# A fused Mamba block and gated FFN on one Trainium2 core: z's products and SiLU, the conv taps, the last FFN product and the second norm at other half steps

## The chip, the cores and the metric

The kernel runs on one NeuronCore of a Trainium2 chip. Its engines are TensorE (PE; its weight loads PEld), VectorE (DVE), ScalarE (ACT), GpSimd (POOL) and SyncE (SP), which only issues DMAs here. The metric is the device time of one execution in microseconds (us), the median of several runs; lower is better.

## The reference

x is (2, 2048, 256) in float32. Two layers with a LayerNorm before and after, each added to its input:

```python
# Mamba block, of LN(x)
h = x * rsqrt(mean(x * x) + EPS) * norm_w
u, z = split(h @ in_proj_w.T)                    # 512 channels each
uc = silu(conv_b + sum(up[:, k:k + L] * conv_w[:, k] for k in range(4)))
dt, Bm, Cm = split(uc @ x_proj_w.T)              # 16 states
dt = softplus(dt @ dt_proj_w.T + dt_proj_b)
h_t = exp(dt * A) * h_(t-1) + dt * Bm * uc ;  y_t = sum_n h_t * C_t
out = ((y + uc * D) * silu(z)) @ out_proj_w.T + x
x1 = x + LN(out)
# FFN, of LN(x1)
g = silu(v @ w1.T * s1) * (v @ w2.T * s2)
g = gelu(g @ h1.T * sh1) ;  g = gelu(g @ h2.T * sh2)
result = x1 + LN(g @ w3.T * s3)
```

The FFN's weights hold -1, 0 and 1.

## The kernel before

The 4096 tokens are 16 chunks of 256. Channels lie on the partitions: a tile of 128 x 256 is 128 channels of one chunk. The program is a software pipeline written out by hand: `body(c, ...)` runs once per chunk, and in it four stages of four different chunks stand side by side: **scan** (the 16 states of chunk c), **head** (norm, in_proj, conv, x_proj and dt of chunk c + 1), **tail** (out_proj, x1, the first two FFN layers of chunk c - 1) and **end** (second hidden layer, last product w3 and the output of chunk c - 2). A body has 32 *half steps* (`hs`), two per state. In each half step every engine does its part of the scan first or last and, by `if hs == ...`, its part of the other stages. Each engine has an own instruction list in program order; they meet only at semaphores, which `Steps` names (`head_act.at(h, "u0")` is the count that the named event of chunk h brings). So an instruction that waits holds up all that its engine has behind it. Bodies 0 and 1 have no end stage, body 15 has no head.

The scan, per half step: ScalarE makes the decay (`dA`, exp, two of 128 x 255, L1304); VectorE runs the recurrence over 128 x 512 (L1723, it needs the decay and, in even half steps, GpSimd's product `S`, L591); TensorE transposes four tiles (L809, `turn`); VectorE adds the transposed state, times C, into `acc` (L1737, `gather`). GpSimd's product for a state waits for the transpose that last read its slot of `S`.

What the change touches, all in the same bodies:
- x1's norm: VectorE's statistics (half step 8), GpSimd's nine small operations `normal` (8, L573 to L576), ScalarE's `normed` into `o` (10, L1336), TensorE's four transposes (12, L1006), a rounded copy `xf_hi` on ScalarE (14) and the rest `xf_lo` on VectorE (15, L1783). The FFN's first layers `a` (w1) and `b` (w2) need both halves; ScalarE reads the `a` (16 and 17, L1465), SiLU them at 18 (L1432), VectorE multiplies by `b` (19 to 21, L1814).
- head: TensorE makes z (10, 11) and u (12, 13) from `w_in`, all into the two banks `hP`; VectorE copies z out (12, L1747) before u may take the banks; ScalarE copies u (13, 14, L1378), then applies the last tap and the bias in place for all four tiles (`cbase`, L1384); VectorE adds the other three taps (15 to 17, L1757); ScalarE takes the SiLU of uc and of z at 18 (L1437, L1440) with a table load before and after.
- end: ScalarE's GELU in two halves at 11 (L1497), roundings `hi2` at 12 and 13 (L1503), GpSimd's low halves at 12 and 13 (L661), w3's 32 products at 14 (L969, L970), ScalarE's copy at 15 (L1523), statistics on VectorE at 17.

The FFN's banks are the two `fP`, taken in turn in the order of the list `USES`; `last_reader` names the event that frees one. Matmuls of float32 pass over the array more than once, so four of the program show as eight in the trace; the FFN's are of the rounded type (fp32r) with a high and a low half. If some weight were not exact in that type, each FFN product would take weights streamed by DMA (`stream`); with this reference's data that branch is not run.

## Time and profile before

| | us |
|---|---|
| median of 3 runs | 1510.74 (1508.67 to 1510.95) |
| the profiled execution | 1509.34 |
| its span, first to last instruction | 1507.6 |
| busy: TensorE, VectorE | 1310.3, 1308.9 |
| busy: ScalarE, GpSimd | 1199.0, 1135.0 |
| mean granted TensorE clock | 0.929 of 2.4 GHz |

The span lies inside the time of the execution, 1.7 us around it. Busy shares are means over a pipeline in which every engine waits for others at some place of each body; where time goes is read from the waits, from the chain that ended last and from the timelines of one body.

### The profile page before, as it was taken

The numbers are of one execution on the slowest core, as the hardware profiler recorded it, in microseconds if no ns is written. First come the engines' busy times: TensorE is split into PE (matmuls) and PEld (weight loads), VectorE is DVE, ScalarE is ACT, GpSimd is POOL, SyncE is SP. The second block draws the span as 40 slices with busy tenths as digits, with TensorE's granted clock in tenths as the row PEclk, the third lists the DMA queues.
The fourth block names the chain that finished last, engine by engine and source line by source line (L and its number), as shares of the span: only waits on it lengthen the run. The fifth ranks groups of instructions, "written<-read, shape, count | busy, mean of one in ns | idle before, by whom it ended". The sixth has DMA issues, their size and how long they took to land.

```text
span 1507.6 us, 27022 instructions
## 1 busy us (share of the span) xinstructions
PE 1310.3 (87%) x9264; PEld 1191.4 (79%) x9264; DVE 1308.9 (87%) x1993; ACT 1199.0 (80%) x2605; POOL 1135.0 (75%) x1351
## 2 busy tenths in 40 slices
PE   6565799898989989898998989899998989898897
PEld 4243689797978979797888879788887979787797
DVE  6999998998989899898989889898989989897842
ACT  6555688888888889888888888888888888887753
POOL 4646678878878787887878888787888888777620
PEclk8576799999999999999999999999999999998999
DMA  7400111111101111110111111011111111010000
GB/s 275 145 22 23 42 29 32 41 34 37 37 23 44 31 44 34 37 38 20 44 37 38 37 38 38 20 41 36 38 37 37 38 29 39 23 45 23 30 4 17
DMA packets 39169, 63.21 MB, mean 42 GB/s; under 512 B 5249, under 2 KB 19457, under 8 KB 38929
## 3 DMA queue, kind: packets, MB, share of 16 engines
q10 hardware_dynamic: 18944, 33.83, 7.3%
q1 hardware_dynamic: 19984, 26.02, 5.4%
q8 instruction: 170, 2.79, 0.8%
q14 instruction: 71, 0.57, 0.1%
HBM read 55.38 MB, written 4.46 MB: 40 GB/s over the span
## 4 chain that ended last, share of the span: by engine, by line
PE 30%; DVE 29%; ACT 27%; issue 9%; POOL 3%; DMA 1%; SPq 0%; ACTq 0%; DVEq 0%; POOLq 0%
DVE S L1723 10%; DVE acc L1737 7%; PE fP L785 6%; PE fP L786 6%; ACT dA L1304 5%; PE sT L809 4%; DVE hP L1757 4%; PE fP L773 3%; ACT Rw L1497 2%; PE hP L773 2%; PE hP L952 2%; ACT Rw L1432 2%; POOL Glo L661 2%; DVE fP L1792 2%; ACT hP L1384 2%
## 5 line engine op out<-in xcount | busy, mean ns | idle before, releaser
L591 POOL TENSOR_TENSOR S<-X,Bs 128x1024 f32<-128x1024 f32 x255 | 609.8, 2391 | 153.3 <-PE sT L809 117.5
L1723 DVE TENSOR_TENSOR_SCAN S<-dA,S 128x512 f32<-128x512 f32 x512 | 620.4, 1212 | 55.9 <-POOL S L594 26.3
L1304 ACT ACTIVATE dA<-delta,A 128x255 f32<-128x255 f32 x1024 | 444.2, 468 | 214.1 <-DVE S L1723 213.6
L809 PE MATMUL sT<-ident,S 128*128 128x128 f32 x2048 | 323.9, 285 | 82.1 <-DVE acc L1737 78.1
L785 PE MATMUL fP<-Ghi,w_h 128*128 128x256 f32 x1512 | 381.0, 291 | 0.4 <-ACT Rw L1491 0.4
L786 PE MATMUL fP<-Glo,w_h 128*128 128x256 f32 x1512 | 364.2, 280 | 0.0
L1737 DVE SCALAR_TENSOR_TENSOR acc<-sT,CT,acc 128x512 f32<-128x512 f32 x480 | 347.2, 726 | 14.9 <-PE sT L809 14.9
L809 PEld LDWEIGHTS sT<-ident,S 128*128 128x128 f32 x2048 | 244.9, 146 | 124.6 <-DVE S L1723 62.2
L785 PEld LDWEIGHTS fP<-Ghi,w_h 128*128 128x128 f32 x1512 | 284.8, 188 | 6.3 <-ACT Rw L1491 4.3
L786 PEld LDWEIGHTS fP<-Glo,w_h 128*128 128x128 f32 x1512 | 284.9, 188 | 0.0
L661 POOL TENSOR_TENSOR Glo<-Rw,Ghi 128x1024 fp32r<-128x1024 f32 x86 | 203.3, 2371 | 74.4 <-ACT Ghi L1503 52.0
L785 PE MATMUL fP<-xf_hi,w 128*128 128x256 f32 x480 | 139.7, 322 | 28.5 <-DVE Rw L1814 15.3
L785 PEld LDWEIGHTS fP<-xf_hi,w 128*128 128x128 f32 x480 | 104.0, 217 | 38.4 <-DVE Rw L1814 19.2
L786 PE MATMUL fP<-xf_lo,w 128*128 128x256 f32 x480 | 133.7, 309 | 0.0
L773 PE MATMUL hP<-e_sp,w_in 128*128 128x256 f32 x496 | 122.5, 392 | 4.7 <-DVE z L1747 3.3
L773 PEld LDWEIGHTS hP<-e_sp,w_in 128*128 128x128 f32 x496 | 93.0, 197 | 16.5 <-DVE z L1747 3.6
L786 PEld LDWEIGHTS fP<-xf_lo,w 128*128 128x128 f32 x480 | 105.0, 219 | 0.0
L1491 ACT ACTIVATE Rw<-fP,col 128x256 f32<-128x256 f32 x202 | 92.7, 459 | 5.0 <-PE fP L786 3.9
L1757 DVE SCALAR_TENSOR_TENSOR hP<-u_ext,col,hP 128x256 f32<-128x256 f32 x180 | 74.3, 480 | 24.1 <-ACT hP L1384 24.1
L969 PE MATMUL fP<-w,Ghi 128*128 128x256 f32 x224 | 61.8, 311 | 25.7 <-POOL Glo L661 25.7
L969 PEld LDWEIGHTS fP<-w,Ghi 128*128 128x128 f32 x224 | 46.8, 209 | 32.1 <-POOL Glo L661 32.1
L594 POOL TENSOR_TENSOR S<-S,carried 128x4 f32<-128x4 f32 x255 | 56.8, 223 | 20.0
(280 smaller groups left out, 2425.2 us busy)
## 6 DMA issues: line engine op xcount, KB each, us to landing
Bs<-b_rows ACTq DMA_DIRECT2D x128, 256.0 KB, 3.2
xh<-in_x SPq DMA_DIRECT2D x16, 256.0 KB, 2.8
xt<-in_x SPq DMA_DIRECT2D x16, 256.0 KB, 3.2
out<-x SPq DMA_DIRECT2D x15, 256.0 KB, 2.2
Rw<-in_w SPq DMA_DIRECT2D x4, 512.0 KB, 4.4
Rw<-in_h SPq DMA_DIRECT2D x4, 512.0 KB, 6.0
delta<-in_h SPq DMA_DIRECT2D x3, 512.0 KB, 4.4
X<-in_h SPq DMA_DIRECT2D x3, 512.0 KB, 7.2
```

What stands on the lines that cost most here:

```text
L591: pool.tensor_tensor(s[:, :, :], X[par][:, :, :], row[:, None, :].broadcast_to([P, DT, T]), ALU.mult).then_inc(scan_pool.sem, 1)
L661: return pool.tensor_tensor(Glo[:, rows, :], Rw[:, rows, :], Ghi[:, rows, :].bitcast(F32), ALU.subtract)
L773: mm = pe.matmul(dst, lhs(i), rhs(i), start=(i == 0), stop=(i == k - 1))
L785: pe.matmul(dst, w[:, i, cols_], hi[:, i, :], start=(j == 0), stop=False)
L786: mm = pe.matmul(dst, w[:, i, cols_], lo[:, i, :], start=False, stop=(j == last))
L809: mm = pe.transpose(sT[t][:, d * P:(d + 1) * P], S[slot(third, n)][:, d, t * P:(t + 1) * P], ident[:, :])
L969: pe.matmul(dst, Ghi[:, k, tok], w_3[:, k, :], start=(k == 0), stop=False)
L1304: a = act.activation(dA[half][:, i, 1:], delta[par][:, d, 1:], ACT.Exp, scale=A[:, d * N + n:d * N + n + 1])
L1491: act.activation(Rw[:, m, :], bank[:, 0, :], ACT.Copy, scale=scale).then_inc(steps.sem, 1)
L1723: a = dve.tensor_tensor_scan(pair, dA[half][:, :, :].rearrange("p d t -> p (d t)"), pair, 0.0, ALU.mult, ALU.add)
L1737: a = dve.scalar_tensor_tensor(y, sT[t][:, :], w, y, ALU.mult, ALU.add)
L1757: a = dve.scalar_tensor_tensor(u, u_ext[:, d, k:k + T], c_("conv_w", d * CONV + k), u, ALU.mult, ALU.add)
```

## The change

- TensorE makes u at half steps 12 and 13 and z at 17 and 18, z into the ring `fP` (two more uses, `z0` and `z1`, between the `a` and the `b`). At 18 z1 stands ahead of the first `b` products.
- VectorE no longer copies z. ScalarE takes z's SiLU straight from the bank, at 18, ahead of the other SiLUs.
- The base is made in two pairs, each behind its copy of u, all in 14; the taps move to 16, 17 and 18, `xf_lo` to 16.
- w3's product moves from 14 to 15, with the high halves ahead of the low ones for the first 128 tokens; its readers move one half step later too. The first `a` and `b` products move from 15, 16, 17 to 16, 17, 18.
- GpSimd: x1's factors from 8 to 9; both low halves `lo2` at 13, behind the scan's product.
- ScalarE: x1's norm from 10 to 11, between the two GELUs (behind the last scaled product); the rounding `hi1_1` from 0 to 1.
- In half step 3 TensorE takes the high products of `h2_0` and `h2_1` together, ahead of the out product.

The core of the diff (left out: the streamed branch, the semaphores' lists, the shift of each reader by one):

```diff
         USES = (["yT0", "yT1", "out"] + [f"h2_{m}" for m in range(2, HM)] + ["xfT", "w3"] + [f"a{i}" for i in range(HM // 2)]
-                + [f"b{i}" for i in B_ORDER] + [f"h1_{m}" for m in range(HM)])
+                + ["z0", "z1"] + [f"b{i}" for i in B_ORDER] + [f"h1_{m}" for m in range(HM)])
...
@@ gpsimd
-                if hs in (5, 8):
+                if hs in (5, 9):
...
-                if hs in (12, 13):
-                    low_part(end_act, g, f"hi2_{hs - 12}", hs - 12).then_inc(end_pool.sem, 1)
+                if hs == 13:
+                    for half in range(2):
+                        low_part(end_act, g, f"hi2_{half}", half).then_inc(end_pool.sem, 1)
...
@@ tensor
-                if 10 <= hs < 14:
-                    q = hs - 10
+                if hs in (12, 13):
+                    q = hs - 12
...
+                if hs in (17, 18):
+                    q = hs - 17
...
+                        steps, chunk, name = last_reader(h - 1, f"z{q}")
+                        pe.wait_ge(steps.sem, steps.at(chunk, name))
+                    for d in range(2):
+                        m = DT + 2 * q + d
+                        mm = products(bank_z(h, hp, q)[:, d, :], lambda k: w_in[:, k, m * P:(m + 1) * P],
                                       lambda k: hT[:, k, :], KM)
                     mm.then_inc(head_pe.sem, 1)
...
                 for t in range(TT):
...
+                    for half in range(2):
+                        pe.wait_ge(end_act.sem, end_act.at(g, f"hi2_{half}"))
+                        for k in range(half * HM // 2, (half + 1) * HM // 2):
+                            pe.matmul(bank[:, t, :], Ghi[:, k, toks[t]], w_3[:, k, :], start=(k == 0), stop=False)
+                    for half in range(2):
+                        pe.wait_ge(end_pool.sem, end_pool.at(g, f"lo2_{half}"))
+                        for k in range(half * HM // 2, (half + 1) * HM // 2):
+                            mm = pe.matmul(bank[:, t, :], Glo[:, k, toks[t]], w_3[:, k, :],
+                                           start=False, stop=(k == HM - 1))
                 mm.then_inc(end_pe.sem, 1)
...
-                parts = {15: (0, (0, 1)), 16: (0, (2, 3)), 17: (1, B_ORDER[:2]), 20: (1, B_ORDER[2:])}
+                parts = {16: (0, (0, 1)), 17: (0, (2, 3)), 18: (1, B_ORDER[:2]), 20: (1, B_ORDER[2:])}
...
-                if hs == 14:
+                if hs == 15:
...
+                    if head and hs == 18:
+                        head_step(c + 1, 1 - par, hs)
                     if tail and hs != 3:
                         tail_step(c - 1, 1 - par, hs)
-                    if head:
+                    if head and hs != 18:
                         head_step(c + 1, 1 - par, hs)
...
@@ scalar
                 if hs == 14:
-
-                    act.wait_ge(head_act.sem, head_act.at(h, "u1"))
-                    for d in range(DT):
-                        u = hP[(d // 2 + 1) % 2][:, d % 2, :]
-                        a = act.activation(u, u, ACT.Identity,
-                                           scale=c_("conv_w", d * CONV + CONV - 1), bias=c_("conv_b", d))
-                    a.then_inc(head_act.sem, 1)
+                    for q in range(2):
+                        act.wait_ge(head_pe.sem, head_pe.at(h, f"u{q}"))
+                        act.copy(u_ext[:, 2 * q:2 * q + 2, CONV - 1:], hP[1 - q][:, :, :]).then_inc(head_act.sem, 1)
+                        act.wait_ge(head_act.sem, head_act.at(h, f"u{q}"))
+                        for d in (2 * q, 2 * q + 1):
...
+                        a.then_inc(head_act.sem, 1)
...
             def silus(h, hp, f, fp, head, tail):
 
+                if head:
+                    staging_free(h, 6)
+                    act.wait_ge(tail_pe.sem, tail_pe.at(h - 2, "out"))
+                    for q in range(2):
+                        act.wait_ge(head_pe.sem, head_pe.at(h, f"z{q}"))
+                        act.activation(z[hp][:, 2 * q:2 * q + 2, :], bank_z(h, hp, q)[:, :, :],
+                                       ACT.Silu).then_inc(head_act.sem, 1)
...
-                    act.wait_ge(head_vec.sem, head_vec.at(h, "z1"))
-                    act.activation(z[hp][:, :, :], z[hp][:, :, :], ACT.Silu).then_inc(head_act.sem, 1)
...
-                if hs == 10:
-                    act.wait_ge(tail_ln.sem, tail_ln.at(f, "x_nmr"))
-                    normed(o, x1[fp], tsm, 6).then_inc(tail_act.sem, 1)
...
                 if hs == 11:
+                    xf_norm(g + 1, 1 - gp)
                     gelu(g, end_act, f"h2_{HM - 1}", 1)
...
@@ vector
-                if hs == 12:
-                    if h == 1:
-                        dve.wait_ge(stage_marked, max(s for s in range(S_COUNT) if STAGE_BUF[s] == 6) + 1)
-                    dve.wait_ge(tail_pe.sem, tail_pe.at(h - 2, "out"))
-                    for q in range(2):
-                        dve.wait_ge(head_pe.sem, head_pe.at(h, f"z{q}"))
-                        dve.tensor_scalar(z[hp][:, 2 * q:2 * q + 2, :], hP[(q + 1) % 2][:, :, :], 1.0, None,
-                                          ALU.mult).then_inc(head_vec.sem, 1)
-                if hs in (15, 16, 17):
-                    k = hs - 15
-                    if k == 0:
-                        dve.wait_ge(head_act.sem, head_act.at(h, "cbase"))
-                    else:
+                if hs in (16, 17, 18):
+                    k = hs - 16
+                    if k > 0:
                         dve.wait_ge(head_vec.sem, head_vec.at(h, f"tap{k - 1}"))
                     for d in range(DT):
+                        if k == 0 and d % 2 == 0:
+                            dve.wait_ge(head_act.sem, head_act.at(h, f"base{d // 2}"))
```

TensorE's order in a body with all four stages, half steps 10 to 14, before: behind the branch's end come z0, the transposes of the scan (`sT<-ident,S`), z1, then x1's transposes (`fP<-ident,o`), u0 and u1.

```order
L1043 UNCONDITIONAL_BRANCH
L773 MATMUL hP<-e_sp,w_in 128x256 x4
L809 MATMUL sT<-ident,S 128x128 x4
L773 MATMUL hP<-e_sp,w_in 128x256 x4
L809 MATMUL sT<-ident,S 128x128 x4
L1006 MATMUL fP<-ident,o 128x128 x4
L773 MATMUL hP<-e_sp,w_in 128x256 x4
L809 MATMUL sT<-ident,S 128x128 x4
L773 MATMUL hP<-e_sp,w_in 128x256 x4
L809 MATMUL sT<-ident,S 128x128 x4
L1046 COMPARE_AND_BRANCH
```

And with the change, up to the branch that holds w3 (the change's file has other line numbers):

```order
L1073 UNCONDITIONAL_BRANCH
L816 MATMUL sT<-ident,S 128x128 x8
L1036 MATMUL fP<-ident,o 128x128 x4
L780 MATMUL hP<-e_sp,w_in 128x256 x4
L816 MATMUL sT<-ident,S 128x128 x4
L780 MATMUL hP<-e_sp,w_in 128x256 x4
L816 MATMUL sT<-ident,S 128x128 x8
L1076 COMPARE_AND_BRANCH
```

The first two groups of products are gone from there, and two of the scan's transposes stand together ahead of x1's; the last of the scan's transposes of half step 15 now comes ahead of w3's branch.

GpSimd's order in half steps 9 to 15 before, from the last of x1's small operations (`tsm`) on: product (`S<-X,Bs`) and its small addition for three states, with both low halves (`Glo`) between the second and the third.

```order
L576 TENSOR_TENSOR tsm<-tsm 128x2
L605 TENSOR_TENSOR carried<-zeros 128x32
L591 TENSOR_TENSOR S<-X,Bs 128x1024
L594 TENSOR_TENSOR S<-S,carried 128x4
L591 TENSOR_TENSOR S<-X,Bs 128x1024
L594 TENSOR_TENSOR S<-S,carried 128x4
L661 TENSOR_TENSOR Glo<-Rw,Ghi 128x1024 x2
L591 TENSOR_TENSOR S<-X,Bs 128x1024
L594 TENSOR_TENSOR S<-S,carried 128x4
```

With the change, from the last of x1's small operations, which now has the first of these products ahead of it:

```order
L584 TENSOR_TENSOR tsm<-tsm 128x2
L599 TENSOR_TENSOR S<-X,Bs 128x1024
L602 TENSOR_TENSOR S<-S,carried 128x4
L599 TENSOR_TENSOR S<-X,Bs 128x1024
L602 TENSOR_TENSOR S<-S,carried 128x4
L669 TENSOR_TENSOR Glo<-Rw,Ghi 128x1024 x2
L599 TENSOR_TENSOR S<-X,Bs 128x1024
```

The low halves now stand behind the product of half step 13, not ahead of it.

## Rows read from the trace of the kernel before

**Rows 1.** Page, part 1; a stretch: busy us of each engine, granted clock, DMA.

```profile
PE 1310.3 (87%) x9264; PEld 1191.4 (79%) x9264; DVE 1308.9 (87%) x1993; ACT 1199.0 (80%) x2605; POOL 1135.0 (75%) x1351
...
774.10:860.60 86.50, 78.73 (x575) 72.93 (x574) 78.10 (x121) 74.07 (x162) 71.53 (x84) 0.96 0.12 36
```

**Rows 2.** Waits, in total: us, times, longest.

```profile
DVE hP L1757 <- ACT hP L1384: 24.1, 15, 1.7
...
PE fP L969 <- POOL Glo L661: 25.7, 28, 4.0
```

**Rows 3.** Timeline of VectorE, body 7: start us, us, instruction, [idle before it].

```profile
681.70 1.22 DVE L1723 TENSOR_TENSOR_SCAN S<-dA,S 128x512 f32<-128x512 f32 x1 [1.36 <-POOL S L594]
...
684.30 0.68 DVE L1747 TENSOR_SCALAR z<-hP 128x512 f32<-128x512 f32 x1
...
685.97 1.21 DVE L1723 TENSOR_TENSOR_SCAN S<-dA,S 128x512 f32<-128x512 f32 x1
...
694.61 1.66 DVE L1757 SCALAR_TENSOR_TENSOR hP<-u_ext,col,hP 128x256 f32<-128x256 f32 x4 [1.72 <-ACT hP L1384]
...
698.45 0.75 DVE L1737 SCALAR_TENSOR_TENSOR acc<-sT,CT,acc 128x512 f32<-128x512 f32 x1 [1.06 <-PE sT L809]
...
709.48 1.66 DVE L1814 SCALAR_TENSOR_TENSOR Rw<-fP,col,Rw 128x256 f32<-128x256 f32 x4 [0.90 <-ACT Rw L1432]
...
714.52 1.22 DVE L1723 TENSOR_TENSOR_SCAN S<-dA,S 128x512 f32<-128x512 f32 x1 [0.84 <-ACT dA L1304]
...
771.94 0.68 DVE L1747 TENSOR_SCALAR z<-hP 128x512 f32<-128x512 f32 x1
```

**Rows 4.** Chain of waits, same stretch: start us, us, what.

```profile
679.52 1.08 ACT o L1336 x2
...
688.62 1.75 POOL Glo L661
...
693.95 0.21 PE fP L970
...
709.88 0.48 DVE Rw L1814
```

**Rows 5.** Timeline of ScalarE, same body.

```profile
686.71 0.87 ACT L1304 ACTIVATE dA<-delta,A 128x255 f32<-128x255 f32 x2
...
699.45 1.73 ACT L1465 ACTIVATE Rw<-fP,col 128x256 f32<-128x256 f32 x4
...
707.09 1.28 ACT L1432 ACT_TABLE_LOAD   x1
708.38 2.00 ACT L1432 ACTIVATE Rw<-Rw 128x1024 f32<-128x1024 f32 x2
710.29 1.06 ACT L1437 ACTIVATE uc<-hP 128x512 f32<-128x512 f32 x2
```

**Rows 6.** Timeline of GpSimd, same body.

```profile
678.98 2.41 POOL L591 TENSOR_TENSOR S<-X,Bs 128x1024 f32<-128x1024 f32 x1
...
688.62 4.70 POOL L661 TENSOR_TENSOR Glo<-Rw,Ghi 128x1024 fp32r<-128x1024 f32 x2 [2.29 <-ACT Ghi L1503]
```

**Rows 7.** Timeline of TensorE: bodies 0 and 7; stretches of 1.7 us with granted clock.

```profile
82.87 3.44 PE L773 MATMUL hP<-e_sp,w_in 128*128 128x256 f32 x8 [3.33 <-DVE z L1747]
...
681.27 1.89 PE L773 MATMUL hP<-e_sp,w_in 128*128 128x256 f32 x8
...
685.60 0.60 PE L1006 MATMUL fP<-ident,o 128*128 128x128 f32 x4
...
693.37 0.58 PE L969 MATMUL fP<-w,Ghi 128*128 128x256 f32 x1 [1.15 <-POOL Glo L661]
...
697.81 0.60 PE L809 MATMUL sT<-ident,S 128*128 128x128 f32 x4
...
693.62:695.32 1.70, 1.70 (x9) 1.70 (x10) 0.71 (x2) 1.70 (x5) 1.70 (x1) 0.50 0.00 0
...
722.52:724.22 1.70, 0.40 (x4) 0.16 (x3) 1.70 (x3) 1.70 (x5) 1.70 (x2) 1.00 0.44 146
```

More of the change, by code:

```diff
@@ L179, in build @@
         head_vec = Steps(sem("head_vec"),
-                         ["z0", "z1", "tap0", "tap1", "tap2",
+                         ["tap0", "tap1", "tap2",
                           "sum", "res", "delta"])
@@ L338, in reader @@
                     return tail_vec, c - 1, "xf_lo"
+                if name[0] == "z":
+                    return head_act, c + 1, f"zs{name[1]}"
                 if name == "w3":
@@ L350, in last_reader @@
                 of_end = USES[at] == "w3" or USES[at].startswith("h2")
-                if end if of_end else tail:
+                of_head = USES[at][0] == "z"
+                if c < CHUNKS - 1 if of_head else end if of_end else tail:
                     return reader(c, USES[at])
@@ L358, in bank_h2, with bank_z @@
             return hP[m] if m < 2 else ring(gp, f"h2_{m}")
+        def bank_z(h, hp, q):
+            return fP[1] if h == 1 else ring(1 - hp, f"z{q}")
         LAST = CHUNKS - 1
@@ L473, in body @@
                     with sp.If(some_lo[0] != 0):
+                        if end:
+                            for t in range(TT):
+                                with sp.Fori(0, HM) as k:
+                                    sp.wait_ge(end_piece_used.sem,
+                                               end_piece_used.at(c - 2, 0) - 1 + LAYER_PIECES + t * HM + k)
+                                    sp.dma_start(w_piece[:, :], w3.rearrange("(k p) n -> k p n", p=P)[k])\
+                                      .then_inc(end_piece_in.sem, 16)
                         with sp.Fori(0, HM) as m:
@@ L699, in body @@
                         carry_in(c, 1, False if seq_start is None else seq_start)
-                    if end and hs == 13:
-                        end_step(c - 2, par, hs)
                     if tail and hs in (5, 7):
@@ L708, in body @@
                         head_factors(h)
-                    if end and hs != 13:
+                    if end:
                         end_step(c - 2, par, hs)
@@ L935, in hidden2, with hidden2_high, hidden2_low @@
                     .then_inc(end_pe.sem, 1)
-            def hidden2_first(g, m):
+            def hidden2_high(g):
                 pe.wait_ge(head_vec.sem, head_vec.at(g + 2, "delta"))
                 pe.wait_ge(tail_act.sem, tail_act.at(g, "hi1_0"))
-                for k in range(HM // 2):
-                    pe.matmul(hP[m][:, 0, :], w_h2[:, k, m * P:(m + 1) * P], Ghi[:, k, :], start=(k == 0), stop=False)
+                for m in range(2):
+                    for k in range(HM // 2):
+                        pe.matmul(hP[m][:, 0, :], w_h2[:, k, m * P:(m + 1) * P], Ghi[:, k, :],
+                                  start=(k == 0), stop=False)
+            def hidden2_low(g, m):
                 pe.wait_ge(end_pool.sem, end_pool.at(g, "lo1_0"))
@@ L976, in last_product @@
-                if stream:
-                    pe.wait_ge(end_piece_used.sem, end_piece_used.at(g, END_PIECES - 1))
-                    mm = pe.nop()
+                bank = ring(gp, "w3")
+                toks = [slice(t * P, (t + 1) * P) for t in range(TT)]
+                if stream:
+                    pe.wait_ge(end_pool.sem, end_pool.at(g, "lo2_1"))
+                    for t in range(TT):
+                        for k in range(HM):
+                            pe.wait_ge(end_piece_in.sem, end_piece_in.piece(g, LAYER_PIECES + t * HM + k))
+                            pe.matmul(bank[:, t, :], Ghi[:, k, toks[t]].bitcast(F32), w_piece[:, :],
+                                      start=(k == 0), stop=False)
+                            pe.matmul(bank[:, t, :], Glo[:, k, toks[t]].bitcast(F32), w_piece[:, :], start=False,
+                                      stop=(k == HM - 1)).then_inc(end_piece_used.sem, 1)
+                    pe.wait_ge(end_piece_used.sem, end_piece_used.at(g, END_PIECES - 1))
+                    pe.nop().then_inc(end_pe.sem, 1)
+                    return
@@ L1545, in body @@
                         end_step(c - 2, par, hs)
+                    if tail and hs == 11 and not end:
+                        xf_norm(c - 1, 1 - par)
                     if tail and hs not in (19, 22):
@@ L1841, in body @@
                         stats(ahead_vec, h, ("x_stats", "x_aggr"), xh, hstat, hmv)
-                    if tail and hs == 15:
+                    if tail and hs == 16:
                         split_input(c - 1, 1 - par)
```

57 lines of the change are left out of this document (22 added, 35 removed).

## The prediction

> **What bounds the kernel now.** I read the page first: VectorE and TensorE are both busy 87% of the span, no engine is full [rows 1]. Cut into stretches of 86.5 us, the bodies in the middle are alike: 78 us of VectorE, 79 of TensorE, 74 of ScalarE, 72 of GpSimd [rows 1]. The limit is waiting between engines, and one body stands for all. I take body 7 (z's copies at 684.30, those of body 8 at 771.94: a body is 87.64 us) [rows 3], and VectorE idles over 8 us of it. The waits in total then name what idles: the taps wait for ScalarE's base 24.1 us in 15 times, w3's products for GpSimd's low halves 25.7 in 28 [rows 2].
>
> The chain of waits joins these into one path through half steps 10 to 21 [rows 4]: x1's norm on ScalarE (679.52), the GELU table, two GELUs, a table again, the roundings, the low halves on GpSimd (688.62), w3's products (such as 693.95), the scan's transpose, the taps on VectorE, scans, the SiLUs, the second product's multiplies (709.88). VectorE's own list shows where it stands still: 1.36 us for GpSimd at half step 12, 1.72 for the base at 15, 1.06 for the transpose behind w3 at 16, 0.84 for a decay at 21 [rows 3].
>
> **The change part by part**, in times of body 7. Everything up to 676 is taken as it is; between two instructions of an engine I count from start to start, some 0.08 us under the rows' durations.
>
> *z off VectorE.* Two copies from 684.30 go; the scan behind them starts at 685.97, so 1.67 us per body with their wait [rows 3]. The SiLU of z stays on ScalarE, as two of 128x512 like uc's (1.06 us for both [rows 5]).
>
> *GpSimd's factors for x1 (half step 8 to 9).* The nine small operations that end just before the product at 678.98 now run behind it (2.41 us) [rows 6]. The product starts some 1.8 us sooner, as soon as its slot is free, and VectorE's 1.36 at half step 12 goes; the factors are ready at about 682.5.
>
> *x1's norm between the GELUs.* On ScalarE nothing is added, only moved: 1.08 us from 679.52 to behind the first GELU. The chain from there to the decay at 686.71 has no gap before and keeps its length [rows 4, 5]. VectorE's scan of half step 14 needs that decay (ready at 687.6), so only a part of what VectorE has saved so far can be taken there. xf is ready when norm, first GELU, the last scaled product and the norm have passed, at about 684.3 instead of 680.5.
>
> *TensorE without z in 10 and 11.* Before, z0 and z1 (1.73 us each, started at 681.27) cover the time up to the transposes of x1 (685.60) [rows 7]. Now TensorE has nothing from about 681.8 until xf at 684.3, then 0.44 for the transposes, 1.73 for u0, 0.5 for the scan's transpose: 687.0. GpSimd's product of half step 13 waits for that one and now stands ahead of both low halves (before, behind them): 687.1 + 2.6 + 2 x 2.35 gives both at 694.4, against 693.32 before [rows 6]. Then TensorE has 20 products of w3 left (24 before, since the eight high ones now go first). Before, those took 4.44 us (693.37 to 697.81), most of them at 0.21 us each at 1.2 GHz (granted clock 0.50 in that stretch, behind a wait of 1.15 us and a shorter one), the rest at 0.12, at 2.4 GHz [rows 4, 7]. With again some 3 us at half clock: 3.7 us. The next transpose would be issued at 698.1, against 697.81.
>
> *What that transpose releases is later work.* Before it is half step 15's, and VectorE reads it at 698.45 in 16; now w3 stands one half step later, so VectorE has a scan and a gather more behind it (1.13 + 0.65 us) [rows 3]. The base is now made per pair, right behind each copy, and needed one half step later: the 1.72 goes [rows 3]. Base and copies cost ScalarE the same as before, all in half step 14.
>
> *From the transpose to the scan of half step 21*, the chain is then on TensorE and ScalarE: transpose (0.36) and a0, a1 (16 products at 0.12), with ScalarE's four reads of them ending 3.35 us after the transpose's issue (1.73 us for four [rows 5]); the decay (0.85) and the reads of a2 (0.8), which free z0's bank, 5.05; z0 1.75, transpose 0.4, z1 1.9 [rows 7], 9.1; z1's SiLU, 0.55; the two SiLUs of the first branch and the two of uc, 2.9; the table, 1.3 [rows 5]; the decay, 0.95: 14.8 us in all. The SiLU table (1.28) waits for z0 and lies beside z1. It gives 698.1 + 14.8 = 712.9, against 714.52: **1.6 us per body**. VectorE's own way comes to the same: tap1, scan, gather, statistics, tap2, scan, gather end at 707.0, the multiplies wait for the SiLU at 708.7 (before 709.48), and with 1.57 + 1.8 + 0.8 us more the scan is due at 712.9. Both must give way to gain more. TensorE's a, z and b products lie close together there and I cost their order at nothing else.
>
> *The clock behind the new gap.* No gap of over 2 us without matmuls stands in a steady body before. The nearest rows on one side: in a stretch of 1.7 us with 0.40 busy, between full ones, the clock stays at 1.00; on the other: 3.33 us idle in body 0, and the eight passes behind it take 3.44 us instead of 1.89 [rows 7]. The new 2.5 us lie between. The transposes, u0 and the scan's transpose are 2.6 us of work on the path: at worst 1.7 us later, at best nothing. The gap is nearer to w3's waits (clock at half) than to the short one, so I take a drop in most bodies, but seldom over all of this work: 0.9 us. That leaves 1.6 - 0.9 = 0.7 us.
>
> *The rest.* hi1_1's rounding one half step later lets ScalarE's decay of half step 1 come a cast (about 1 us) sooner, but the scan of half step 8 waits for GpSimd's chain that starts with ScalarE's carry, ahead of both: nothing. hidden2's high products ahead of the out product save TensorE some 0.5 us where it is not waited for: nothing. Body 0 has z0 and z1 in one bank at half clock and still gains its copies and the base's wait, 1 us net; body 1, without w3, 2 us. Body 15 has no head: nothing.
>
> Sum: 13 x 0.7 + 3 = 12 us off the profiled execution's 1509.3, so 1497.3; the median of the runs shown stands 1.4 above that execution: **1498.5**.
>
> *A rule against a row.* ScalarE's SiLU table load now waits for z0; before, it began at once. The row shows 1.28 us and the next activation 1.29 us after the load's start (707.09, 708.38) [rows 5]. The Trainium skill (ScalarE: Activation LUTs, What ACT_TABLE_LOAD costs) gives 2.66 us for a switch, with a drain. By the page z1's SiLU would come 0.9 us later a body, and the sum would be 0.7 - 0.9 for a body, 1510 in all.
>
> **The rivals.** (1) *The gap costs no clock.* Then 1.6 a body: 13 x 1.6 + 3 = 24, 1487. For it: the clock stayed up over the short gap [rows 7]; against: w3's. Chance 0.25.
> (2) *w3 too late, slower.* Place: the low halves behind u0 and GpSimd's product. If the drop costs the full 1.7 and all 20 products of w3 run at 0.21 (4.3 us), the transpose is issued at 694.4 + 1.7 + 4.3 = 700.4, the scan of 21 at 715.2: 0.65 us lost a body, 13 x 0.65 - 3 = 5.5: 1516. It decides at a transpose issued at 699.7. For it: w3 has two longer waits ahead of it now; against: both extremes at once in every body. Chance 0.08.
> (3) *Little or nothing comes of it*: one of those extremes holds, the transpose comes at 699.4 to 699.9, and z0 and z1 in 10 and 11 were worth about what their copies cost: 1503 to 1511. Chance 0.12.
> (4) *The exposed table load*: if a pause as long as the load (1.28) follows it, z0's SiLU ends at z0 + 3.1 and z1's 0.9 us later than reckoned, in 14 bodies 12 us back: 1510. No row shows such a pause: 0.02. The Trainium skill's page above has this rule.
> That the change does not do what it says is excluded: z's copies are gone from VectorE's order.
>
> **How the numbers follow.** My forecast, a drop in most bodies, has 0.53, and by itself 1491 to 1505. With (1) and part of (3) the range is 1484 to 1508. A difference of 0.2% (3 us) is what a measurement can tell. Faster by more: forecast, (1) and half of (3), 0.84; same: the other half and (4), 0.08; slower: (2), 0.08.
>
> **What would show it.** Right: VectorE busy some 20 us less, no wait for the base, half step 12's wait for GpSimd gone; TensorE idle about 2.5 us ahead of x1's transposes with the granted clock falling there; a body of about 86.9 us; ScalarE waiting for z0 ahead of the SiLU table. Wrong: bodies at 86.0 with a full clock behind the gap (rival 1), or VectorE waiting over 3 us for the transpose behind w3 in half step 17 (rival 2). A wait of VectorE that stands in none of these places would make the whole step wrong.

## The result, and the profile after

The changed kernel takes **1533.11 us** (median of 4 runs, 1532.08 to 1533.89) against 1510.55 of the kernel before beside it: ratio 1.0151, 95% interval 1.0134 to 1.0169. I had forecast 1498.5 and a range of 1484 to 1508. The time went the other way and lies outside the range. The span of the profiled execution went from 1507.6 to 1530.7 us.

The page of the kernel after, part 1, answering to [rows 1]:

```profile
PE 1312.6 (86%) x9264; PEld 1203.8 (79%) x9264; DVE 1291.0 (84%) x1963; ACT 1203.4 (79%) x2620; POOL 1132.7 (74%) x1351
```

Busy time of a stretch of 86.5 us from the scan of half step 9 in body 7 (columns as in [rows 1]), and of the stretch in which w3's last 20 products run:

```profile
682.80:769.30 86.50, 77.71 (x557) 72.42 (x557) 74.82 (x114) 72.19 (x156) 69.10 (x84) 0.94 0.11 33
...
702.50:706.90 4.40, 4.40 (x20) 4.40 (x21) 2.01 (x3) 1.71 (x6) 2.49 (x2) 0.50 0.00 0
```

VectorE's work fell by 17.9 us, as the change wants, and the kernel got slower: what the copies gave back was lost again elsewhere. Waits in total, after (answering to [rows 2]):

```profile
POOL S L599 <- PE sT L816: 163.0, 81, 9.2
DVE acc L1778 <- PE sT L816: 54.7, 40, 5.0
PE fP L1007 <- POOL Glo L669: 37.6, 27, 1.6
PE fP L918 <- POOL Glo L669: 34.3, 14, 3.1
DVE S L1764 <- POOL S L602: 31.3, 42, 1.6
```

The same waits before (L591, L900 and L594 are L599, L918 and L602 of after):

```profile
POOL S L591 <- PE sT L809: 117.5, 70, 7.0
PE fP L900 <- POOL Glo L661: 13.4, 15, 1.6
DVE S L1723 <- POOL S L594: 26.3, 19, 3.6
```

GpSimd stands 45 us longer for the scan's transposes, TensorE 21 us longer for the low half of hidden1's second product. Neither stood in my sum. VectorE's list of body 7, after (with [rows 3]; body 7 begins 7.78 us later here, so 7.78 is taken off where a time is compared with before):

```profile
695.49 1.22 DVE L1764 TENSOR_TENSOR_SCAN S<-dA,S 128x512 f32<-128x512 f32 x1 [2.72 <-ACT dA L1337]
702.57 0.88 DVE L1790 SCALAR_TENSOR_TENSOR hP<-u_ext,col,hP 128x256 f32<-128x256 f32 x2 [0.25 <-ACT hP L1415]
708.02 0.75 DVE L1778 SCALAR_TENSOR_TENSOR acc<-sT,CT,acc 128x512 f32<-128x512 f32 x1 [3.44 <-PE sT L816]
718.40 1.66 DVE L1847 SCALAR_TENSOR_TENSOR Rw<-fP,col,Rw 128x256 f32<-128x256 f32 x4 [2.02 <-ACT Rw L1470]
730.30 1.22 DVE L1764 TENSOR_TENSOR_SCAN S<-dA,S 128x512 f32<-128x512 f32 x1 [1.27 <-POOL S L602]
```

The wait of 1.36 at half step 12 is gone and that for the base is 0.25 instead of 1.72. In their place stand 3.44 us for the transpose behind w3 (1.06 before), 2.02 for ScalarE's SiLU (0.90) and a new 1.27 for GpSimd in half step 24. The 2.72 us ahead of the scan of half step 14 is time saved before it that cannot be used there, since the decay is not ready earlier; I had reckoned with that. TensorE of the same body (answering to [rows 7]):

```profile
692.21 0.66 PE L1036 MATMUL fP<-ident,o 128*128 128x128 f32 x4 [2.51 <-ACT o L1369]
692.70 1.89 PE L780 MATMUL hP<-e_sp,w_in 128*128 128x256 f32 x8
...
700.18 0.74 PE L1007 MATMUL fP<-w,Glo 128*128 128x256 f32 x4 [1.04 <-POOL Glo L669]
702.50 1.22 PE L1007 MATMUL fP<-w,Glo 128*128 128x256 f32 x4 [1.58 <-POOL Glo L669]
703.52 1.91 PE L1003 MATMUL fP<-w,Ghi 128*128 128x256 f32 x8
705.22 1.91 PE L1007 MATMUL fP<-w,Glo 128*128 128x256 f32 x8
706.93 1.05 PE L816 MATMUL sT<-ident,S 128*128 128x128 f32 x4
...
714.89 1.89 PE L780 MATMUL fP<-e_sp,w_in 128*128 128x256 f32 x8
716.64 0.38 PE L792 MATMUL fP<-xf_hi,w 128*128 128x256 f32 x1
...
718.63 1.03 PE L816 MATMUL sT<-ident,S 128*128 128x128 f32 x8
...
733.85 0.39 PE L918 MATMUL fP<-Ghi,w_h 128*128 128x256 f32 x1 [1.63 <-POOL Glo L669]
```

Two things are to be seen. All 20 products of w3 behind the second wait run at 1.2 GHz (granted clock 0.50 in the second stretch above), and the gap of 2.51 us ahead of x1's transposes costs nothing here: u0 takes its 1.89. And from z1 (714.89) to the next transposes of the scan (718.63) there are 3.7 us, and then eight transposes at once, those of half steps 19 and 20. Between them stand 16 products, the first part of w2's (`b2` and `b3`), from 716.64 on. GpSimd pays for it:

```profile
719.31 2.40 POOL L599 TENSOR_TENSOR S<-X,Bs 128x1024 f32<-128x1024 f32 x1 [3.30 <-PE sT L816]
...
725.30 2.36 POOL L669 TENSOR_TENSOR Glo<-Rw,Ghi 128x1024 fp32r<-128x1024 f32 x1
...
731.45 2.35 POOL L669 TENSOR_TENSOR Glo<-Rw,Ghi 128x1024 fp32r<-128x1024 f32 x1
```

The second low half ends at 733.80, and there TensorE takes up hidden1's products (L918) after 1.63 us of idling.

A table makes the kernels comparable: the start of each scan on VectorE less the start of half step 9's in body 7, in us, read from the VectorE timelines. The last column is the body's length; the experiments in it come below.

| kernel | hs 13 | 16 | 17 | 18 | 20 | 21 | 24 | next 9 |
|---|---|---|---|---|---|---|---|---|
| before | 11.01 | 21.22 | 25.72 | 29.99 | 36.09 | 39.56 | 46.02 | 87.70 |
| after | 7.17 | 16.27 | 20.56 | 27.45 | 37.17 | 39.73 | 47.50 | 88.74 |
| e1_b_in_19 | 7.12 | 16.79 | 20.72 | 26.63 | 36.06 | 38.62 | 45.04 | 86.65 |
| e2_w3_warm | 7.20 | 16.50 | 20.55 | 26.39 | 35.81 | 38.37 | 46.15 | 88.93 |
| e3_both | 7.07 | 16.28 | 20.56 | 25.04 | 34.49 | 37.05 | 43.43 | 85.03 |
| e5_z_back | 10.47 | 16.71 | 20.65 | 27.20 | 34.86 | 38.33 | 44.78 | 86.40 |
| e9_z_back_warm | 10.45 | 16.69 | 20.63 | 25.58 | 33.25 | 36.72 | 43.16 | 84.77 |
| e8_z_alone_b19 | 8.50 | 21.22 | 26.56 | 30.84 | 37.98 | 40.54 | 46.89 | 88.58 |

After leads before by 5 us at half steps 16 and 17, and all of it is gone by half step 20. Some 1.6 us of the lead are work moved and not saved: each tap (1.57 us) now comes one half step later.

### The profile page after: what moved, and what is told of

It is laid out like the page before. It is cut to its first block, busy times and chain, and to the rows that moved or that the text cites. A ratio compares the mean times of both kernels' runs of the same rounds, so it can differ in the third digit from the quotient of the medians.

```text
span 1530.7 us, 26993 instructions
## 1 busy us (share of the span) xinstructions
PE 1312.6 (86%) x9264; PEld 1203.8 (79%) x9264; DVE 1291.0 (84%) x1963; ACT 1203.4 (79%) x2620; POOL 1132.7 (74%) x1351
## 4 chain that ended last, share of the span: by engine, by line
PE 43%; POOL 20%; DVE 16%; ACT 11%; issue 9%; SPq 0%; DMA 0%; POOLq 0%; ACTq 0%; DVEq 0%
POOL S L599 8%; PE fP L792 8%; PE fP L793 8%; POOL Glo L669 8%; PE sT L816 7%; PE fP L780 6%; DVE S L1764 5%; DVE acc L1778 4%; PE fP L1007 2%; PE hP L780 2%; ACT dA L1337 2%; ACT Rw L1498 2%; ACT L1530 1%; PE fP L1003 1%; ACT Rw L1530 1%
## 5 line engine op out<-in xcount | busy, mean ns | idle before, releaser
L599 POOL TENSOR_TENSOR S<-X,Bs 128x1024 f32<-128x1024 f32 x255 | 609.7, 2391 | 202.2 <-PE sT L816 163.0
L816 PE MATMUL sT<-ident,S 128*128 128x128 f32 x2048 | 328.0, 290 | 61.1 <-DVE acc L1778 57.1
L816 PEld LDWEIGHTS sT<-ident,S 128*128 128x128 f32 x2048 | 251.1, 149 | 100.1 <-DVE S L1764 43.9
L792 PE MATMUL fP<-xf_hi,w 128*128 128x256 f32 x480 | 127.1, 301 | 3.6 <-DVE Rw L1847 1.9
L793 PE MATMUL fP<-xf_lo,w 128*128 128x256 f32 x480 | 120.2, 287 | 0.0
L1524 ACT ACTIVATE Rw<-fP,col 128x256 f32<-128x256 f32 x202 | 93.2, 461 | 16.3 <-PE fP L793 13.5
L792 PEld LDWEIGHTS fP<-xf_hi,w 128*128 128x128 f32 x480 | 95.4, 199 | 7.7 <-ACT z L1464 3.7
L793 PEld LDWEIGHTS fP<-xf_lo,w 128*128 128x128 f32 x480 | 95.1, 198 | 0.0
L1007 PE MATMUL fP<-w,Glo 128*128 128x256 f32 x224 | 50.4, 377 | 37.6 <-POOL Glo L669 37.6
L1007 PEld LDWEIGHTS fP<-w,Glo 128*128 128x128 f32 x224 | 42.7, 272 | 43.2 <-POOL Glo L669 43.2
L1847 DVE SCALAR_TENSOR_TENSOR Rw<-fP,col,Rw 128x256 f32<-128x256 f32 x120 | 50.8, 474 | 29.8 <-ACT Rw L1470 29.8
L602 POOL TENSOR_TENSOR S<-S,carried 128x4 f32<-128x4 f32 x255 | 56.6, 222 | 20.0
L1498 ACT ACTIVATE Rw<-fP,col 128x256 f32<-128x256 f32 x120 | 49.6, 472 | 22.7 <-PE fP L793 22.1
```

The costliest lines, as they stand in the source:

```text
L599: pool.tensor_tensor(s[:, :, :], X[par][:, :, :], row[:, None, :].broadcast_to([P, DT, T]), ALU.mult).then_inc(scan_pool.sem, 1)
L792: pe.matmul(dst, w[:, i, cols_], hi[:, i, :], start=(j == 0), stop=False)
L793: mm = pe.matmul(dst, w[:, i, cols_], lo[:, i, :], start=False, stop=(j == last))
L816: mm = pe.transpose(sT[t][:, d * P:(d + 1) * P], S[slot(third, n)][:, d, t * P:(t + 1) * P], ident[:, :])
L1007: mm = pe.matmul(bank[:, t, :], Glo[:, k, toks[t]], w_3[:, k, :], start=False, stop=(k == HM - 1))
L1498: act.activation(Rw[:, m, :], ring(1 - fp, f"a{i}")[:, t, :], ACT.Copy, scale=c_("w1_s", m)).then_inc(tail_act.sem, 1)
```

## The experiments

Each carries its time beside runs of the kernel before on the same chip; "before" is 1508.6 to 1510.6 in all of them.

**The order of the `b` products.** My first theory: the first two `b` products, at half step 18 behind z1, keep the transposes of half steps 19 and 20 waiting. One number puts them behind those of 19:

```diff
-                parts = {16: (0, (0, 1)), 17: (0, (2, 3)), 18: (1, B_ORDER[:2]), 20: (1, B_ORDER[2:])}
+                parts = {16: (0, (0, 1)), 17: (0, (2, 3)), 19: (1, B_ORDER[:2]), 20: (1, B_ORDER[2:])}
```

> The changed kernel, with b2 and b3 (the first half of the second FFN product) moved from half step 18 to 19 on TensorE, so that the scan's transposes of half step 19 no longer stand behind products which wait for z's SiLUs. Theory A (the order z, b, transpose on TensorE is what costs: GpSimd's product waits 3.30 us for that transpose, and its low halves and the first hidden layer come late): GpSimd's product starts 2 us sooner, VectorE's wait of 1.27 us for it at half step 24 goes, a body is 0.9 us shorter, in all about 12 us less than the changed kernel: 1521. Theory B (the products of w3 at half clock are what costs, and the order is hidden behind them): within 3 us of the changed kernel's 1533.

Measured: 1498.34, ratio 0.9930 (0.9912 to 0.9949). Theory A had the direction and a third of the size (12 us). This one number is worth 35 us and turns the change into a small gain. TensorE, body 7:

```profile
678.04 1.01 PE L1036 MATMUL fP<-ident,o 128*128 128x128 f32 x4 [2.57 <-ACT o L1369]
678.85 3.26 PE L780 MATMUL hP<-e_sp,w_in 128*128 128x256 f32 x8
...
699.60 1.89 PE L780 MATMUL fP<-e_sp,w_in 128*128 128x256 f32 x8
701.33 0.60 PE L816 MATMUL sT<-ident,S 128*128 128x128 f32 x4
...
703.60 0.60 PE L816 MATMUL sT<-ident,S 128*128 128x128 f32 x4
```

GpSimd there:

```profile
702.01 2.41 POOL L599 TENSOR_TENSOR S<-X,Bs 128x1024 f32<-128x1024 f32 x1 [1.23 <-PE sT L816]
```

The transposes follow z1 at once, GpSimd waits 1.23 us instead of 3.30, and the wait for hidden1's low half falls from 34.3 to 18.5 us in total. In this body the gap ahead of x1's transposes does cost clock: u0 takes 3.26 us. The granted clock thus falls in some bodies at u0, in some at w3. Over bodies 2 to 14 of each trace, u0 ran at half clock, in part or whole, in 3 bodies of after and 4 of e1; half or more of w3's 32 products did in 3 of before, 10 of after and only 5 of e1.

**w3's clock.** Idle matmuls (128x128, into a bank whose content has been read, for which they have a wait of their own) ahead of the two waits for the low halves:

```diff
+                        if t == 0:
+                            pe.wait_ge(acc_vec.sem, acc_vec.at(g + 2, "y0_6"))
+                            for _ in range((4, 6)[half]):
+                                pe.matmul(sT[0][:, 0:P], ident[:, :], ident[:, :], start=True, stop=True)
                         pe.wait_ge(end_pool.sem, end_pool.at(g, f"lo2_{half}"))
```

> The changed kernel, with 4 and 6 idle matmuls (128x128 of the identity, into the bank of the scan's next transposes) ahead of w3's two waits for the low halves, to keep TensorE's clock up. Theory B: the 20 products of w3 behind the second wait take 2.4 us instead of 4.43, the transpose and a0, a1 behind them run at full clock too, all up to z1 comes 2.0 to 2.5 us sooner: 1.5 to 2 us a body, 20 to 26 us in all, 1507 to 1513. Theory A alone: GpSimd's product still waits for the transpose behind b3, which now also comes sooner, so at least half of this shows under A too; under 5 us less would mean that w3 is on no path.

Measured: 1527.98, ratio 1.0133 (1.0113 to 1.0153). Only 5 us by the medians, 3 by the ratios, whose intervals overlap with that of after; my expectation missed. w3 does run at full clock, but what it gives is lost again: u0 is at half clock in 9 of 13 bodies (3 in after), as in body 7, where it takes 2.88 us. There GpSimd waits 3.81 and 3.23 us for transposes, and hidden1's products start after a wait of 3.06 us and at half clock:

```profile
690.56 2.88 PE L780 MATMUL hP<-e_sp,w_in 128*128 128x256 f32 x8
...
729.93 0.46 PE L918 MATMUL fP<-Ghi,w_h 128*128 128x256 f32 x1 [3.06 <-POOL Glo L669]
```

Both mends together:

> Both edits, b2 and b3 in half step 19 and idle matmuls ahead of w3's waits. If A and B are two separate costs the gains add: 1533 - 12 - 22 = 1499, below the kernel before. If they are one path, the same as the better one of the two alone, within 3 us.

Measured: **1484.26, ratio 0.9838 (0.9819 to 0.9856)**. Better than both kernels. TensorE, body 7:

```profile
681.38 0.74 PE L1011 MATMUL fP<-w,Glo 128*128 128x256 f32 x4 [0.25 <-POOL Glo L669]
681.96 1.10 PE L1003 MATMUL fP<-w,Ghi 128*128 128x256 f32 x8
682.90 1.11 PE L1011 MATMUL fP<-w,Glo 128*128 128x256 f32 x8
```

Eight products take 1.1 us instead of 1.91, and half step 18 starts 2.4 us sooner than in after (25.04 for 27.45 in the table). With w3 at full clock in both (e2 against e3) the order is worth 43.7 us; so its price is not hidden behind w3's clock.

The four kernels after, e1, e2 and e3 have bodies in each state of the clock, so that the order can be judged between like bodies. Lengths of bodies 2 to 13 in us, from one scan of half step 9 to the next, read from the four traces (number of bodies):

| at half clock | `b` at 18 (after, e2) | `b` at 19 (e1, e3) |
|---|---|---|
| nothing | 87.5 to 87.6 (5) | 85.0 (15) |
| u0, in part or whole | 88.9 to 89.3 (10) | 86.4 to 86.7 (5) |
| w3 | 88.7 to 88.9 (8) | 87.6 to 87.8 (3) |
| both | 90.3 (1) | 89.1 (1) |

The order costs 2.6 us a body where w3 has its clock and 1.1 where it has not. From the bodies of after it takes 18 us in this way (1.2 + 2.6 + 2 x 2.5 + 8 x 1.1). w3 at half clock costs 2.7 us in the right order, and e1 has five such bodies fewer: another 13.5. Less 1.6 for one more drop at u0, this gives 30 us, and the profiled executions of the two kernels lie 30.1 apart (the medians 35, since the profiled execution of e1 is the slowest of its four).

**x1's norm back in half step 10** (GpSimd's factors in 8), first on the changed kernel, then on the one with both mends:

```diff
-                if hs in (5, 9):
+                if hs in (5, 8):
...
-                    xf_norm(g + 1, 1 - gp)
...
-                    if tail and hs == 11 and not end:
+                    if tail and hs == 10:
```

> The changed kernel, with x1's norm back in half step 10 on ScalarE and its factors back in 8 on GpSimd. Theory: the late norm is a cost of its own, since the transposes, u0, the scan's transpose, GpSimd's product and the low halves hang on it; back in 10 TensorE has no gap of 2.5 us, the low halves end about 1.4 us sooner (then bound by ScalarE's roundings), 1.0 to 1.4 us a body: 1514 to 1520. Rival: GpSimd's factors ahead of the scan's product take VectorE's 1.3 us at half step 12 again and eat it: 1530 to 1536.

Measured: 1524.20, ratio 1.0105 (1.0086 to 1.0125), 9 us less than after and between the two expectations.

> Run e3 (b2, b3 in 19 and idle matmuls ahead of w3's waits: 1484.3) with x1's norm back in half step 10 and its factors in 8. If the 9 us that this gave on the changed kernel (run e4) came from the chain norm, u0, GpSimd's product, low halves, w3, they are there again: 1474 to 1479. If they only made up for the late b products: 1483 to 1490.

Measured: 1486.35, ratio 0.9841 (0.9824 to 0.9859), against 1484.26. The late norm costs nothing once the rest is mended: the 9 us made up for what the late `b` products had lost.

**z's products back in 10 and 11**, with VectorE's copies and the SiLU from SBUF as before, all else as in the changed kernel:

```diff
-                if hs in (12, 13):
-                    q = hs - 12
+                if 10 <= hs < 14:
+                    q = hs - 10
...
-                if hs in (17, 18):
-                    q = hs - 17
...
+                if hs == 12:
...
+                        dve.tensor_scalar(z[hp][:, 2 * q:2 * q + 2, :], hP[(q + 1) % 2][:, :, :], 1.0, None,
+                                          ALU.mult).then_inc(head_vec.sem, 1)
```

> The changed kernel with z as before it: products in half steps 10 and 11, VectorE's two copies at 12, z's SiLU from SBUF as the last of 18; all else (w3 in 15, taps in 16 to 18, x1's norm between the GELUs, b2 and b3 in 18) stays as changed. Theory A: b2 and b3 no longer wait for z's SiLUs, so GpSimd's product does not wait behind them, and the copies fall mostly into the 2.7 us that VectorE now waits for ScalarE's decay: as run e1, 1494 to 1503. Rival (the moves of w3, the taps or the norm are the harm, z's place is not): 1520 to 1533.

Measured: 1512.23 (1506.86 to 1518.34, 10 runs), ratio 1.0024 (1.0010 to 1.0038). Between the two expectations, and scattered. The `b` products stand at 18 here too, but nothing delays them, and the body loses nothing behind the scan of 21 (48.07 us, before 48.14, after 49.01: the table's last column less that of 21). What is left is w3: its low products have a median of 415 ns, as in after, against 276 before. So the next run adds the idle matmuls:

> The change with z as before (products in half steps 10 and 11, copies by VectorE, SiLU from SBUF), and with idle 128-column matmuls ahead of w3's two waits for the low halves. Theory: order of the b products and w3's clock are all that the change loses; with z back the b products have nothing ahead of them, so this should be near the kernel with both mends: 1480 to 1495. Rival: z in 10 and 11 costs its copies and the base's wait (my prediction's own terms, 1.7 us of VectorE a body): then 1500 to 1510, since z's place stays worth some 20 us by itself.

Measured: **1484.06, ratio 0.9836 (0.9818 to 0.9855)**. VectorE waited 3.11 us for the transpose behind w3 without the idle matmuls (body 7 of e5); with them:

```profile
687.71 0.75 DVE L1757 SCALAR_TENSOR_TENSOR acc<-sT,CT,acc 128x512 f32<-128x512 f32 x1 [1.51 <-PE sT L809]
```

1.6 us a body less in body 7, and bodies 2 to 14, 86.3 to 87.7 us before the mend, are all 84.7 to 84.9. With this the move of z is judged: 1484.06 with z at its old place, 1484.26 at its new one. z's move as a whole, with the two copies taken off VectorE, is worth nothing; the rest of the change, with w3 at full clock, is worth the 25 us. Which part of the rest gives them (the base in pairs, the later taps, w3's place and its high halves first) was not taken apart.

**z's move alone** on the kernel before, with the `b` products at 18 behind z1, then at 19 (beside the lines shown: z's places in the ring, its SiLUs from the bank and the copies taken out, as in the change):

```diff
-                if 10 <= hs < 14:
-                    q = hs - 10
+                if hs in (12, 13):
+                    q = hs - 12
...
+                if hs in (17, 18):
+                    q = hs - 17
...
-                parts = {15: (0, (0, 1)), 16: (0, (2, 3)), 17: (1, B_ORDER[:2]), 20: (1, B_ORDER[2:])}
+                parts = {15: (0, (0, 1)), 16: (0, (2, 3)), 18: (1, B_ORDER[:2]), 20: (1, B_ORDER[2:])}
```

> The kernel before with z's move alone (products in 17 and 18 into the FFN's banks, SiLU from PSUM, no copies on VectorE; b2 and b3 go from 17 to 18 behind z1, as in the change). Theory A: the cost comes with this part alone: slower than before, 1515 to 1530. Rival: z's move alone saves what its copies cost, 1490 to 1505, and the harm is in the combination with the later w3.

Measured: 1565.59, ratio 1.0369 (1.0330 to 1.0409): slower, as theory A had it, and by far more than it priced.

> As e6_z_alone, but with b2 and b3 in half step 19 behind the scan's transposes. Theory A: 12 to 30 us less than e6_z_alone and at or below the kernel before: 1495 to 1508. Rival: within 4 us of e6_z_alone.

Measured: 1533.71, ratio 1.0156 (1.0137 to 1.0174). The order is worth 32 us here as well, but the kernel stays 24 us slower than before, where I expected it at or below it. That z's move still costs 24 us shows in VectorE's list, body 7 of this kernel:

```profile
692.12 1.22 DVE L1748 TENSOR_TENSOR_SCAN S<-dA,S 128x512 f32<-128x512 f32 x1 [1.42 <-ACT dA L1324]
...
699.04 1.67 DVE L1774 SCALAR_TENSOR_TENSOR hP<-u_ext,col,hP 128x256 f32<-128x256 f32 x4 [1.73 <-ACT hP L1404]
703.73 0.75 DVE L1762 SCALAR_TENSOR_TENSOR acc<-sT,CT,acc 128x512 f32<-128x512 f32 x1 [1.90 <-PE sT L816]
715.74 1.73 DVE L1831 SCALAR_TENSOR_TENSOR Rw<-fP,col,Rw 128x256 f32<-128x256 f32 x4 [1.87 <-ACT Rw L1459]
```

What the copies gave back is waited for again in front of the taps: half step 16 starts at 21.22 in the table, as before. Then 0.84 us go at w3 (1.90 for 1.06; its low products have a median of 415 ns) and 0.97 at the branch's SiLUs (1.87 for 0.90), which ScalarE takes behind z's:

```profile
712.38 1.28 ACT L1453 ACT_TABLE_LOAD   x1
713.67 1.09 ACT L1453 ACTIVATE z<-fP 128x512 f32<-128x512 f32 x2
714.64 2.01 ACT L1459 ACTIVATE Rw<-Rw 128x1024 f32<-128x1024 f32 x2
```

Of these 1.8 us half comes back at half step 21, where before waits 0.84 us for a decay [rows 3]: the body is 0.9 longer than body 7 of before, which itself is 0.8 above the mean of its kernel (below): 1.7 us against that mean. The mean of e8's bodies 2 to 14 is 88.4, 1.5 above that of before, and 13 times that are 19 of the 24. Two runs tried to take w3's clock and ScalarE's order apart. Idle matmuls (12 and 8) ahead of w3 in this kernel:

> The kernel before with z's move alone and the b products in half step 19 (1533.7), and 12 and 8 idle matmuls ahead of w3's two waits (in that kernel TensorE stands idle 3.95 us ahead of the first wait, since z no longer covers half steps 10 to 13, and all 24 products of w3 run at half clock). If w3's clock is what z's move still costs: 24 products at 0.12 instead of 0.21, 2.1 us in 13 bodies, 1503 to 1512. If it is ScalarE's order (z's SiLUs ahead of the branch's): 1525 to 1534.

Measured: 1537.79, ratio 1.0186 (1.0165 to 1.0206), above both expectations. All of w3 ran at full clock (276 ns), but the run settles nothing: in body 7 the idle matmuls' own wait for VectorE held TensorE up for 2.51 us, and w3 began 1.3 us later than without them (7.07 us behind the statistics of xh, 5.80 in e8). z's SiLUs behind those of the first branch, on the kernel with both mends:

```diff
-                if head:
-                    staging_free(h, 6)
...
                         act.activation(Rw[:, half, :], Rw[:, half, :], ACT.Silu).then_inc(tail_act.sem, 1)
+                if head:
+                    staging_free(h, 6)
```

> The change with both mends (b products in half step 19, idle matmuls ahead of w3's waits; 1484.3), and z's two SiLUs behind the two of the first branch instead of ahead of them. The branch's SiLUs then start as soon as a3 is read, some 2.6 us sooner, and VectorE's multiplies of the branch lose their wait for ScalarE; z0's bank is freed some 2 us later, in which b2 waits, in half step 19. If ScalarE's order is on the path: 1 us a body, 1468 to 1478. If VectorE's multiplies are not on it or b2's wait takes it back: 1481 to 1488. If b2 becomes late: over 1490.

Measured: 1500.31, ratio 0.9944 (0.9928 to 0.9960), 16 us worse: the third branch. VectorE's multiplies lose their wait for ScalarE and get a longer one for TensorE, whose `b` products now wait for z0's bank:

```profile
705.81 1.82 DVE L1851 SCALAR_TENSOR_TENSOR Rw<-fP,col,Rw 128x256 f32<-128x256 f32 x4 [2.72 <-PE fP L793]
```

**w3's clock in the old order.** Idle matmuls ahead of the two waits of the kernel before (e12 has the same lines, with 12 in place of 3):

```diff
+                if not stream:
+                    pe.wait_ge(acc_vec.sem, acc_vec.at(g + 2, "y1_5"))
+                    for _ in range(3):
+                        pe.matmul(sT[1][:, 0:P], ident[:, :], ident[:, :], start=True, stop=True)
                 pe.wait_ge(end_pool.sem, end_pool.at(g, "lo2_0"))
...
                         if t == 0 and k == (0 if stream else HM // 2):
+                            if not stream:
+                                for _ in range(8):
+                                    pe.matmul(sT[1][:, 0:P], ident[:, :], ident[:, :], start=True, stop=True)
                             pe.wait_ge(end_pool.sem, end_pool.at(g, "lo2_1"))
```

> The kernel before, with 3 and 8 idle 128-column matmuls ahead of w3's two waits and nothing else. In body 7 of before some 15 of the 24 products run at 0.21 us instead of 0.12, 1.3 us on the path to half step 15's transpose. Theory that w3's clock sits on the path in the old order too: 1.3 us in 14 bodies, 1490 to 1498. Rival, the path ends elsewhere in the old order (the gain of w3's clock appears only once VectorE's other waits are gone): 1505 to 1511.

Measured: 1509.31, ratio 1.0002 (0.9993 to 1.0012): nothing. The reason lies in the kernel before itself. Its next body, TensorE behind the same wait as in [rows 7]:

```profile
781.01 0.38 PE L969 MATMUL fP<-w,Ghi 128*128 128x256 f32 x1 [1.14 <-POOL Glo L661]
781.23 0.29 PE L970 MATMUL fP<-w,Glo 128*128 128x256 f32 x1
```

Here w3 runs at full clock (granted 1.00 from 781.0 to 785.4). The median of its low products over the whole kernel is 276 ns. Body 7, which I read, was one of the minority at half clock: the bodies of before are 86.4 to 86.6 us nine times, 87.6 to 87.9 four times, and in three of these four (3, 5 and 7) half or more of w3's products ran at half clock. With the idle matmuls they are nearly all 86.6 to 86.8: the long ones gained a microsecond, the short ones lost 0.2. So the rival's number came out, but not its reason: w3's clock is on the path in the old order too, for some 1.2 us (87.7 against 86.5), but it is down in 3 bodies of 13 only.

## Why the prediction was wrong

**Right, by size.** VectorE's work fell by 17.9 us (some 20 forecast). The wait for the base and half step 12's went. The gap ahead of x1's transposes is 2.51 us (2.5). u0 starts at 692.70, 684.92 in times of before. Both low halves end at 702.44, 694.66 in those times (694.4 forecast). The scan of half step 14 gained 1.04 us (1.1). ScalarE waits 0.47 us for z0 ahead of the table.

**The step that failed: "TensorE's a, z and b products lie close together there and I cost their order at nothing else."** This was a term of the sum, set to zero, with two errors in it. The first is the queue, which goes in order: the `b` products at 18 stand ahead of the transposes of 19 and 20, the product on GpSimd waits for those, the head's factors and the low half of hidden1 stand behind it, and hidden1's products behind that. The second is that I stopped counting at the scan of 21, and part of the loss stands behind it: from there to the next half step 9 body 7 takes 48.14 us in before, 49.01 in after and 48.03 in e1; 50.56 in e2 and 47.98 in e3. Measured as one edit, the order is worth 35 us (e1 against after), 44 (e3 against e2), 32 (e8 against e6). In the first two pairs it is 1.1 to 2.6 us a body between bodies of like clock (in e6 body 7 loses 3.8 behind the scan of 21 against e8); the rest there is TensorE's clock, which is at half in more bodies with the wrong order (w3 in 10 of 13 in after and 5 in e1, u0 in 9 of 13 in e2 and 3 in e3). The Trainium skill (TensorE: Matmul & The Clock Gate, The mechanism) says of matmuls that they are strictly first in, first out; by this rule, which the trace bears out (`b2` from 716.64, the transposes at 718.63, 16 products of 0.12 us later), the step should have been costed.

**w3's clock, mis-sized.** I took 3.7 us for the 20 products; they took 4.4 (702.50 to 706.93), and the transposes and first `a` products behind them ran slow too: the next transpose comes 3.08 us after the first instead of 2.32 in e3. That chain of 14.8 us measured 15.6. The drop is no exception as in before: the median of w3's low products is 415 ns in after. It also costs more in the new place: 2.7 us a body (85.0 to 87.7, `b` at 19) against 1.2 in the old one (86.5 to 87.7). It was rival 2's half, and rival 2, both extremes in every body, had 0.08.

**The clock behind the gap.** I forecast a drop in most bodies and took 0.9 us a body at u0. It costs nothing in body 7 of after and some 1.7 in that of e1 (3.26 for 1.89, 1.01 for 0.66). Over bodies 2 to 14 it fell at u0 in 3 of 13 in after and 4 of 13 in e1, at 1.3 to 1.7 us each. So this step failed too, in the kernel's favour.

**The sum.** Forecast for body 7 against body 7: 0.7 less. Measured: 1.04 more (87.70 to 88.74). The 1.8 between them are 1.0 for the transpose behind w3 (issued at 706.93, 699.15 in times of before, for 698.1), 0.8 for the chain from there, 0.9 behind the scan of 21, less the 0.9 for the clock at u0 that was not paid. Another 0.8 a body comes from my choice of body: the mean of before's bodies (from one `o_add` on VectorE to the next, the first left out) is 86.9. Thirteen times 2.55 are 33 of the 35 us by which I missed. That body 7 of before had w3 at half clock was bad luck of the choice, and one more body read beside it would have shown it.

**The rivals.** Rival 1's condition, no drop at u0, held in 10 of 13 bodies, and the time still went the other way; that the kernel with both mends gains 25 us, beside rival 1's 24, does not bear it out, since there w3 runs at full clock and z's move is worth nothing. Rival 2 had the direction and one of the causes, and its mark stands in the trace (VectorE waiting over 3 us for the transpose behind w3), but it priced 5.5 us of a loss of 22.6 and did not have the order. Rival 4, the exposed table load, fell:

```profile
714.70 1.28 ACT L1464 ACT_TABLE_LOAD   x1 [0.47 <-PE fP L780]
715.99 0.60 ACT L1464 ACTIVATE z<-fP 128x512 f32<-128x512 f32 x1
```

The next activation begins 1.29 us after the load does. The Trainium skill (ScalarE: Activation LUTs, What ACT_TABLE_LOAD costs) has 2.66 us for a switch; the trace does not show it.

What stays open: what decides in which bodies the clock falls, and with it why the order of the `b` products also changes w3's clock in the next bodies (median of the low products 415 ns in after, 282 in e1), and how much of z's lone 24 us is the clock and how much ScalarE's order.

## What to carry to other kernels

When a block of work moves on an engine that serves several pipelines in order, list what stands behind it in the queue up to the next body, and follow each consumer there (here transposes, a GpSimd product, its small operations, a low half, the next products) until it meets slack; "they lie close together" is not a price. Compare a body with the mean of all bodies before taking it as typical, and look at the durations of one group over the whole kernel for how often the clock was down. Work taken off the busiest engine counts only if nothing else is waited for right behind it: here z's move, two copies less in each of 15 bodies included, was worth 0 us, while one number in an order table was worth 35.

## What the runs showed of the hardware that I had not expected

- In the same program and place, behind the same wait (1.15 and 1.14 us), w3 ran at 1.2 GHz in one body and at 2.4 GHz in the next. How many bodies get the lower one moved with changes elsewhere: of 13, 3 in before, 10 in after, 5 in e1.
- Filling waits with idle matmuls kept w3 at full clock in every body of e2, e3, e9, e10 and e12; in e7 some 10 of its 32 products still ran at half. It pays where the clock was often down and the work behind the wait is on the path: 28 us (e9 against e5), 14 us (e3 against e1), 5 us (e2 against after, not clear of the noise), nothing on the kernel before, where it was down in 3 bodies of 13. A wait that they need of their own can hold up the work itself (e12: 2.51 us in body 7).
